# A graph network of four layers: both graph attentions run in one pass over the edges, with a chunked softmax inside the fetch pass

## The chip, the cores and the metric

The kernel runs on one core of a Trainium2 chip. The metric is the device time of one execution in microseconds (us); lower is better. The core has a matrix engine (TensorE, "PE" in the profile, with its weight loads as "PEld"), a vector engine (VectorE, "DVE"), a scalar engine (ScalarE, "ACT"), GpSimd ("POOL"), a queue engine (SyncE, "SP") and 16 DMA engines. On-chip memory is SBUF (128 partitions) and PSUM, which TensorE writes; device memory is DRAM.

## What is computed

A graph of 6250 nodes with 128 features each and 106250 edges `src -> dst`, sorted by `dst`. Four layers follow each other, each ending in a layer norm of `x + layer(x)`. Layers 1 and 2 are the two graph attentions that change here:

```python
# layer 1: 4 heads of 32 channels, attention on both ends of the edge
x_l = x @ W_l + b_l;  x_r = x @ W_r + b_r
m = x_l[s] + x_r[d];  m = where(m >= 0, m, 0.2 * m)
e = einsum('ehc,hc->eh', m, att)
e = exp(e - segment_max(e, d)[d])
alpha = e / segment_sum(e, d)[d]
out = segment_sum(alpha * x_l[s], d) + bias
# layer 2: one head, the score is a sum of two numbers
h = x @ W
e = leaky_relu((h @ att_src)[src] + (h @ att_dst)[dst], 0.2)
# the same softmax over the edges of a dst, out = segment_sum(alpha * h[src], dst) + bias,
# then batch norm over the nodes and relu
```

Layer 0 is a distance-dependent attention over the edges grouped by `src`; layer 3 is two graph convolutions (a weighted sum over the edges of each `dst`, then matmuls). Both stay as they are.

## The kernel before

The edges are put in order of their key (`dst` for layers 1 to 3) by a counting sort in the kernel (`sort_edges`), and padded to 882 tiles of 128 edges. Seven tiles are a group (`G = 7`), 126 groups are a pass (`R = 126`). A tile has its 128 edges on the partitions and its features along the free dimension. The keys of a tile lie within 128 nodes from its first key, so a tile's sum over its edges is a matmul with a one-hot matrix `hot` [edge, node], and its result is added into `acc` [feature, node] at a place that a register holds (`bass.ds(base[j], P)`); to spread a value of a node over its edges is a matmul with the transposed one-hot `hot_t`.

Each attention takes three stages, each with its own block of five engine programs, and a barrier of all engines between them.

1. `edge_scores` (lines 657 to 839, one pass in a rolled loop with 3 buffers): POOL fetches the `src` rows of each tile by an indirect DMA (L722). SP writes each group's rows to DRAM again, in edge order (`spill`, L734). ACT's queue loads the 128 rows of `dst` nodes from each tile's first key (`win`, L695). PE spreads the relative keys (L749) and multiplies `hot_t` with the window (L766, 7 matmuls of 128 columns in layer 1, of one column in layer 2). VectorE compares to get `hot_t` (L784) and computes the scores (layer 1: L807 to L813, four instructions of 896 columns a group).
2. `segment_softmax` (L1082): scores are turned so that a row holds 896 successive edges of a head; scans forward and backward over whole rows give each edge its segment's maximum and sum, and a short scan over the 126 rows carries them from row to row. Nothing else runs beside it.
3. `weighted_sum` with `spill` (L842, a second pass): SP reads the spilled rows back (L875), POOL multiplies them with alpha (L861), ACT makes the one-hots with Square and Relu (L899, L901), PE forms the sums (L985), VectorE adds them into two accumulators in turn, `acc` for even tiles and `sum_odd` for odd ones (L948). An addition waits for the one before last, which is the last one on the same accumulator.

Layer 3 uses `gather_sum` (L988), a pass that also fetches with POOL (L1021), but written out in full on POOL, with 9 buffers and the same matmul and additions (L1077, L1034, L1046).

## Time and profile before

| | us |
|---|---|
| median of 3 runs | 10201.19 (10192.85 to 10206.78) |
| the profiled execution, device time | 10204.72 |
| its span, first to last instruction | 10203.0 |
| POOL busy | 6699.8 (66%) |
| PE busy | 5563.8 (55%) |
| DVE busy | 5427.4 (53%) |
| ACT busy | 1575.8 (15%) |
| mean granted TensorE clock | 0.632 |

The busy shares are means over some twenty stages that follow one another behind barriers, so no engine is the bound of the whole. The question for each stage is which engine, or which chain between engines, sets its length. A matmul of f32 numbers appears in the profile as two records, so 7 matmuls are x14.

### The profile page before, as it was taken

The page shows a single profiled execution, that of the slowest core. Times are in us where ns is not written, and L with a number is a line of the kernel's source. Part 1 is how long each engine was busy: PE and PEld are TensorE (multiplying, and loading weights), DVE is VectorE, ACT ScalarE, POOL GpSimd, SP SyncE. Part 2 cuts the span into 40 slices and gives each one's busy share as a digit, 9 for nine tenths or more (in the row PEclk, how much of TensorE's full clock was granted, in tenths as well). Part 3 has the DMA queues.
Part 4 walks back from the last instruction along what each step waited for, and adds up shares of the span by engine and source line. Part 5 has one row for each costly group of instructions (what it writes and reads, how often), then busy time and mean ns, then how long its engine had stood idle before and what let it go on. Part 6 is the DMA issues. An engine that isn't in the chain of part 4 may idle for free. (4 is left out here: it accounts for less than half of the span.)

```text
span 10203.0 us, 143681 instructions
## 1 busy us (share of the span) xinstructions
PE 5563.8 (55%) x34831; PEld 5013.6 (49%) x34831; DVE 5427.4 (53%) x13782; ACT 1575.8 (15%) x3664; POOL 6699.8 (66%) x6579
## 2 busy tenths in 40 slices
PE   6777747777394666644444663444393333333334
PEld 5666637777274666634443453333373333333333
DVE  7666634444867555546666763333465444444445
ACT  0111111111371111110000550000082000000000
POOL 2777737777263777747776436777674777757774
PEclk9555578888695555565555785555596555565556
DMA  0000047777150000045554433333262111221111
GB/s 8 2 2 2 2 121 210 209 209 209 59 181 8 2 2 2 2 121 156 156 156 131 128 107 88 98 99 98 79 196 64 52 53 52 51 56 53 52 52 47
DMA packets 872097, 859.40 MB, mean 84 GB/s; under 512 B 310368, under 2 KB 703464, under 8 KB 871654
## 3 DMA queue, kind: packets, MB, share of 16 engines
q0 software_dynamic: 211680, 350.82, 13.4%
q1 hardware_dynamic: 279328, 391.67, 12.0%
q10 hardware_dynamic: 381024, 116.23, 4.6%
q8 instruction: 18, 0.29, 0.0%
q14 instruction: 47, 0.39, 0.0%
HBM read 651.02 MB, written 207.06 MB: 84 GB/s over the span
## 5 line engine op out<-in xcount | busy, mean ns | idle before, releaser
L766 PE MATMUL scores_ps_x<-scores_win,scores_hot_t 128*128 128x128 f32 (+1 forms) x5292 | 1094.4, 368 | 1154.2 <-DVE scores_act_m L821 686.7
L766 PEld LDWEIGHTS scores_ps_x<-scores_win,scores_hot_t 128*128 128x128 f32 x5292 | 1035.5, 298 | 1228.0 <-DVE scores_act_m L821 702.7
L1077 PE MATMUL sum_ps_sum<-sum_hot,sum_msg 128*128 128x128 f32 x3528 | 841.5, 431 | 1436.0 <-DVE acc L1046 1297.6
L1077 PEld LDWEIGHTS sum_ps_sum<-sum_hot,sum_msg 128*128 128x128 f32 x3528 | 770.7, 330 | 1507.0 <-DVE acc L1046 1353.0
L722 POOL DMA_INDIRECT scores_rows<-h_table,scores_idx x882 | 916.5, 1039 | 427.5 <-issue 264.5
L416 POOL DMA_INDIRECT payload_dst<-load_dst_pay_slot,load_dst_at_i x882 | 872.3, 989 | 438.4 <-issue 266.9
L416 POOL DMA_INDIRECT payload_src<-load_src_pay_slot,load_src_at_i x882 | 864.2, 980 | 438.2 <-issue 275.6
L722 POOL DMA_INDIRECT scores_rows<-kv_table,scores_idx x882 | 836.3, 948 | 420.6 <-issue 255.6
L1021 POOL DMA_INDIRECT sum_rows<-x_table,dst_other x882 | 846.4, 960 | 376.1 <-issue 268.6
L722 POOL DMA_INDIRECT scores_rows<-xl_table,scores_idx x882 | 844.1, 957 | 372.4 <-issue 268.8
L1021 POOL DMA_INDIRECT sum_rows<-conv_table,dst_other x882 | 846.0, 959 | 349.5 <-issue 268.6
L861 POOL TENSOR_TENSOR sum_msg<-sum_rows,scores 128x896 f32<-128x896 f32 x378 | 642.5, 1700 | 270.2 <-PE sum_ps_sum L985 144.4
L985 PEld LDWEIGHTS sum_ps_sum<-sum_hot,sum_msg 128*128 128x128 f32 x5292 | 626.2, 193 | 186.1 <-issue 122.8
L985 PE MATMUL sum_ps_sum<-sum_hot,sum_msg 128*128 128x128 f32 x5292 | 695.2, 284 | 38.8 <-DVE acc L948 31.9
L792 DVE COPY scores_idx<-dst_other 128x7 int32 (+1 forms) x252 | 44.9, 178 | 1084.4 <-DMA scores_rows<-h_table,scores_idx 686.9
L948 DVE TENSOR_TENSOR acc<-acc,sum_ps_sum 128x128 f32 x1512 | 436.7, 289 | 299.8 <-issue 249.5
L342 PE MATMUL load_src_ps_look<-load_src_running,load_src_one_lo_t 128*128 128x50 f32 x1764 | 503.3, 399 | 0.0
L342 PE MATMUL load_dst_ps_look<-load_dst_running,load_dst_one_lo_t 128*128 128x50 f32 x1764 | 499.0, 413 | 0.0
L1034 DVE TENSOR_TENSOR sum_msg<-sum_rows,dst_weight 128x896 f32<-128x896 f32 x126 | 137.7, 1093 | 649.5 <-DMA sum_rows<-x_table,dst_other 649.5
L1034 DVE TENSOR_TENSOR sum_msg<-sum_rows,unit 128x896 f32<-128x896 f32 x126 | 137.8, 1093 | 648.4 <-DMA sum_rows<-conv_table,dst_other 648.4
L342 PEld LDWEIGHTS load_dst_ps_look<-load_dst_running,load_dst_one_lo_t 128*128 128x128 f32 x1764 | 479.8, 332 | 0.0
L342 PEld LDWEIGHTS load_src_ps_look<-load_src_running,load_src_one_lo_t 128*128 128x128 f32 x1764 | 456.4, 319 | 0.0
(394 smaller groups left out, 13073.8 us busy)
## 6 DMA issues: line engine op xcount, KB each, us to landing
spill<-scores_rows SPq DMA_DIRECT2D x378, 448.0 KB
sum_rows<-spill SPq DMA_DIRECT2D x378, 448.0 KB, 3.4
scores_win<-q_table ACTq DMA_DIRECT2D x882, 64.0 KB
scores_win<-xr_table ACTq DMA_DIRECT2D x882, 64.0 KB
payload_src<-load_src_pay_slot,load_src_at_i POOLq DMA_INDIRECT x882, 2.1
scores_rows<-kv_table,scores_idx POOLq DMA_INDIRECT x882
payload_dst<-load_dst_pay_slot,load_dst_at_i POOLq DMA_INDIRECT x882, 2.1
scores_rows<-xl_table,scores_idx POOLq DMA_INDIRECT x882
```

The costliest lines, as they stand in the source:

```text
L342: pe.matmul(ps_look[:, j, 0:HB], one_lo_t[:, s, j, :], running[:, k, :], start=True, stop=True).then_inc(looked, 1)
L416: pool.indirect_dma_start(o.payload, bass.IndirectOffsetOnAxis(ap=at_i[:, s, j:j + 1].bitcast(U32), axis=0), pay_slot[:, s, j, :], None).t ...
L722: pool.indirect_dma_start(rows[:, s, j, :], None, table, bass.IndirectOffsetOnAxis(ap=idx[:, s, j:j + 1].bitcast(U32), axis=0)).then_inc(g ...
L766: mm = pe.matmul(ps_x[:, j, 0:window_w], hot_t[:, s, j, :], win[:, s, j, :], start=True, stop=True)
L792: dve.tensor_copy(idx[:, s], group(o.other, gi + SLOTS)).then_inc(idx_staged, 1)
L861: eng.tensor_tensor(msg[:, s].rearrange("p g (h d) -> p (g h) d", h=heads), rows[:, s].rearrange("p g (h d) -> p (g h) d", h=heads), over_ ...
L948: dve.tensor_tensor(at, at, ps_sum[:, s, j, :], ALU.add).then_inc(added[s][j], 1)
L985: mm = pe.matmul(ps_sum[:, s, j, :], msg[:, s, j, :], hot[:, s, j, :], start=True, stop=True)
L1021: pool.indirect_dma_start(rows[:, g % deep, j, :], None, table, bass.IndirectOffsetOnAxis(ap=o.other[:, t:t + 1].bitcast(U32), axis=0)).th ...
L1034: dve.tensor_tensor(msg[:, n], rows[:, s], over_tiles(group(alpha, g), D), ALU.mult).then_inc(msg_ready, 1)
L1077: mm = pe.matmul(ps_sum[:, n, j, :], msg[:, n, j, :], hot[:, n, j, :], start=True, stop=True)
```

## The change

One function, `attend`, takes the place of the three stages in layers 1 and 2. It fetches the `src` rows once, keeps a ring of 18 groups of them in SBUF (`RING`), and works on a group twice: when its scores are made (step `g`), and 12 steps later (`LAG = 12`) when the rows are multiplied with alpha and summed. The softmax goes chunk by chunk (`CG = 9` groups, 63 tiles, 14 chunks). Its maximum and its sum run on from chunk to chunk (`run_max`, `run_sum`), and where a node's edges go on into the next chunk, what `acc` holds for that node is scaled by `factor`. Spill and its reading back are gone. The one-hots of both kinds are made on ACT. In layer 1 the matmul takes 132 columns and adds the fetched rows themselves through the identity (7 more matmuls a group), since each table row now carries 4 more numbers (0.2 times the product with `att`, made in `node_tables`); VectorE then has one reduction of 896 columns a group instead of four instructions of that size. In layer 2 the fetched row carries its own score as column 129, so VectorE has two instructions of 7 columns for a group's scores. All additions go into one `acc`, and each waits for the one before it. The rows of segment flags that the scans need are made once after the sort (`rows_by_tile` in place of `rows_by_group` for `dst`). All five programs of `attend` are written out, not looped. Windows are loaded from SP's queue instead of ACT's.

The order on each engine is that of the code. What the prediction rests on:

```diff
+            @block.tensor
+            def _(pe):
+                def expand(g):
+                    pe.wait_ge(hot_t_ready, g + 1)
+                    pe.wait_ge(win_in[g % 3], 16 * G * (g // 3 + 1))
+                    if two_sided:
+                        pe.wait_ge(fetched[g % RING], 16 * G * (g // RING + 1))
+                    if g:
+                        pe.wait_ge(scored, g)
+                    for j in range(G):
+                        bank, at = spot(j)
+                        mm = pe.matmul(ps_x[:, bank, at:at + window_w], hot_t[:, g % 2, j, :], win[:, g % 3, j, :],
+                                       start=True, stop=not two_sided)
+                        if two_sided:
+                            mm = pe.matmul(ps_x[:, bank, at:at + window_w], c.ident[:], rows[:, g % RING, j, :],
+                                           start=False, stop=True)
+                    mm.then_inc(expanded, 1)
+                def sums(g):
+                    pe.wait_ge(hot_ready, g + 1)
+                    pe.wait_ge(msg_ready, g + 1)
+                    pe.wait_ge(added, added_before(g))
+                    for j in range(G):
+                        mm = pe.matmul(ps_sum[:, j, :], rows[:, g % RING, j, 0:D], hot[:, g % 2, j, :], start=True, stop=True)
+                    mm.then_inc(summed, 1)
...
+                for g in range(-1, last_step):
+                    k0, k1, k2 = (chunk_at(g, k) for k in range(3))
+                    if g + 1 < R:
+                        fill_t(g + 1)
+                    if k0 is not None:
+                        turn_scores(k0)
+                    if 0 <= g < R:
+                        expand(g)
+                    if k0 is not None:
+                        turn_edges(k0, 0)
+                    if k2 is not None:
+                        turn_alpha(k2)
+                    if 0 <= g - LAG + 1 < R:
+                        fill_d(g - LAG + 1)
+                    if k1 is not None:
+                        turn_edges(k1, 1)
+                    if 0 <= g - LAG < R:
+                        sums(g - LAG)
+                    if k0 is not None:
+                        turn_carries(k0, 0)
+                    if k1 is not None:
+                        turn_carries(k1, 1)
+                        spread_factor()
...
+            @block.vector
+            def _(dve):
+                def additions(g):
...
+                    for j in range(G):
+                        dve.wait_ge(added, done + j)
+                        at = acc[:, bass.ds(base[j], P)]
+                        dve.tensor_tensor(at, at, ps_sum[:, j, :], ALU.add).then_inc(added, 1)
+                        yield
...
+                for g in range(last_step):
+                    k0, k1, k2 = (chunk_at(g, k) for k in range(3))
+                    adds = additions(g - LAG - 1)
+                    if k1 is not None:
+                        whole_max(k1)
+                    if k2 is not None:
+                        weights(k2)
+                    next(adds, None)
+                    if g < R:
+                        mix_in(g)
+                    next(adds, None)
+                    if k0 is not None:
+                        local_max(k0)
+                    if g < R:
+                        reduce_heads(g)
+                    next(adds, None)
+                    if g < R:
+                        score(g)
+                    if k1 is not None:
+                        local_sum(k1)
+                    next(adds, None)
+                    for _ in adds:
+                        pass
+                    if 0 <= g - LAG < R:
+                        message(g - LAG)
+                    if k0 is not None:
+                        carry_max(k0)
+                    if k1 is not None:
+                        carry_sum(k1)
-        edge_scores(nc, c, by_dst, "scores1", xl_table, D, xr_table, D, spill, 0, scores1, H1, "gat2", {"att": att[:]})
-        segment_softmax(nc, c, by_dst, "softmax1", scores1, H1, None, acc)
-        weighted_sum(nc, c, by_dst, "sum1", acc, scores1, H1, spill=spill)
+        attend(nc, c, by_dst, "attend1", xl_table, LW, xr_table, LW, acc, H1, att[:])
-        edge_scores(nc, c, by_dst, "scores2", h_table, D, a_table, 1, spill, 0, scores2, 1, "gat", {"att": att_src[:]})
-        segment_softmax(nc, c, by_dst, "softmax2", scores2, 1, None, acc)
-        weighted_sum(nc, c, by_dst, "sum2", acc, scores2, 1, spill=spill)
+        attend(nc, c, by_dst, "attend2", h_table, D + 1, a_table, 1, acc, 1, None)
```

`mix_in` is three instructions of 384, 384 and 128 columns in layer 1 and one of 7 in layer 2; `reduce_heads` is one of 896 in layer 1 and nothing in layer 2; `score` is three short ones in layer 1 and one in layer 2; `message` is one of 896. `fill_t` and `fill_d` are two short-stack bf16 matmuls each, of 512 and 384 columns. A chunk's softmax work is spread over three steps: `local_max` (4 scans of 128 columns and 9 other instructions in layer 1, 2 scans and 7 others in layer 2), `carry_max`, `whole_max`, `local_sum` (4 or 2 scans and 4 others), `carry_sum`, `weights`, with PE's transposes between them.

How the order moved, on two engines. TensorE in the score pass of layer 1 before: `scores_ps_x` is the spread window, `scores_ps_rel` the spread keys, both for one group, and the sums of the messages are in another stage.

```order
L766 MATMUL scores_ps_x<-scores_win,scores_hot_t 128x128 x7
L749 MATMUL scores_ps_rel<-const_ident_bf,scores_rel 128x128 x7
```

TensorE in `attend` of layer 1 now, from the end of one group's `expand` to the start of the next one's: `attend_ps_x` is the spread window with the rows, `attend_ps_d` the key differences, `attend_ps_sum` the sums of the group 12 steps back.

```order
L1352 MATMUL attend_ps_x<-attend_win,attend_hot_t 128x132
L1355 MATMUL attend_ps_x<-attend_rows,const_ident 128x132
L1339 MATMUL attend_ps_d<-const_minus_pick,attend_rel 128x512
L1339 MATMUL attend_ps_d<-const_minus_pick,attend_rel 128x384
L1364 MATMUL attend_ps_sum<-attend_hot,attend_rows 128x128 x7
L1330 MATMUL attend_ps_d<-attend_flat,const_ones_minus_lane 128x512
L1330 MATMUL attend_ps_d<-attend_flat,const_ones_minus_lane 128x384
L1352 MATMUL attend_ps_x<-attend_win,attend_hot_t 128x132
```

The sums of an earlier group (L1364) now stand between two expansions (L1352 and L1355, seven pairs) on the same queue.

VectorE in the score pass of layer 1 before, one group: the four passes over 896 columns between two index copies.

```order
L792 COPY scores_idx<-dst_other 128x7
L807 TENSOR_TENSOR scores_prod<-scores_ps_x,scores_rows 128x896
L808 REGISTER_ALU
L809 SCALAR_TENSOR_TENSOR scores_act_m<-scores_prod 128x896
L811 TENSOR_TENSOR scores_prod<-scores_act_m,att 128x896
L813 ISA
L813 TENSOR_REDUCE scores<-scores_prod 128x28
L784 TENSOR_SCALAR scores_hot_t<-scores_ps_rel,const_lane 128x896
```

VectorE in `attend` of layer 1 now, the second half of one step: `attend_sc` is the score, the `ISA` rows are the additions' waits, `attend_rows<-attend_rows,attend_alpha` is the message of the group 12 steps back, and the load of `dst_base` begins the next step.

```order
L1492 SCALAR_TENSOR_TENSOR attend_sc<-attend_red,attend_ps_x 128x4
L1526 ISA
L1526 TENSOR_TENSOR acc<-acc,attend_ps_sum 128x128
L1526 ISA
L1526 TENSOR_TENSOR acc<-acc,attend_ps_sum 128x128
L1526 ISA
L1526 TENSOR_TENSOR acc<-acc,attend_ps_sum 128x128
L1526 ISA
L1526 TENSOR_TENSOR acc<-acc,attend_ps_sum 128x128
L1508 TENSOR_TENSOR attend_rows<-attend_rows,attend_alpha 128x7x128
L1513 TENSOR_LOAD dst_base
```

The message (L1508) now stands behind the score of the newest group and behind four additions, which go into `acc` one after the other.

## Rows read from the trace of the kernel before

**Rows 1.** Stretches of layers 1 and 2: busy time by engine, clock, DMA share, GB/s

```profile
4453.00:5580.00 1127.00, 518.11 (x2646) 456.70 (x2646) 694.35 (x760) 24.99 (x126) 844.14 (x882) 0.58 0.51 155
5580.00:5700.00 120.00, 16.55 (x68) 12.60 (x68) 105.72 (x87) 15.74 (x13) 8.28 (x4) 0.51 0.00 0
5700.00:6017.00 317.00, 288.26 (x2016) 222.94 (x2016) 212.66 (x885) 247.12 (x253) 213.95 (x126) 0.96 0.59 183
6145.00:7350.00 1205.00, 493.54 (x2646) 459.90 (x2646) 465.86 (x760) 24.96 (x126) 916.51 (x882) 0.50 0.37 97
7350.00:7397.00 47.00, 6.92 (x26) 4.08 (x26) 33.02 (x38) 4.86 (x4) 2.07 (x1) 0.50 0.00 1
7397.00:7716.00 319.00, 288.44 (x2016) 222.94 (x2016) 215.83 (x886) 246.92 (x252) 212.32 (x126) 0.96 0.59 182
sum 3135.00, PE 1611.81 PEld 1379.17 DVE 1727.44 ACT 564.59 POOL 2197.26; mean PE 268.63 PEld 229.86 DVE 287.91 ACT 94.10 POOL 366.21
```

**Rows 2.** Timeline of a stretch of the gather pass (start us, us)

```profile
9502.26 0.95 POOL L1021 DMA_INDIRECT sum_rows<-conv_table,dst_other  x1 [0.30 <-issue]
9502.52 3.35 PE L1077 MATMUL sum_ps_sum<-sum_hot,sum_msg 128*128 128x128 f32 x14 [5.89 <-DVE sum_msg L1034]
...
9503.51 0.95 POOL L1021 DMA_INDIRECT sum_rows<-conv_table,dst_other  x1 [0.30 <-issue]
...
9509.92 1.09 DVE L1034 TENSOR_TENSOR sum_msg<-sum_rows,unit 128x896 f32<-128x896 f32 x1 [5.05 <-DMA sum_rows<-conv_table,dst_other]
9510.95 0.29 DVE L1046 TENSOR_TENSOR acc<-acc,sum_ps_sum 128x128 f32 x1
...
9511.16 0.28 DVE L1046 TENSOR_TENSOR sum_odd<-sum_odd,sum_ps_sum 128x128 f32 x1
...
9511.30 1.00 PE L1077 MATMUL sum_ps_sum<-sum_hot,sum_msg 128*128 128x128 f32 x3 [5.43 <-DVE acc L1046]
```

**Rows 3.** Timeline of the sum pass of layer 1

```profile
5702.37 0.92 PE L975 MATMUL sum_ps_diff<-const_minus_pick,sum_rel_rows 8*128 8x512 bf16 x2 [4.95 <-DMA sum_rel_rows<-rel_rows_dst]
...
5900.86 0.55 PE L975 MATMUL sum_ps_diff<-const_minus_pick,sum_rel_rows 8*128 8x512 bf16 x2
5900.98 0.29 DVE L948 TENSOR_TENSOR acc<-acc,sum_ps_sum 128x128 f32 x1 [0.20 <-DVE acc L948]
...
5901.34 1.83 PE L985 MATMUL sum_ps_sum<-sum_hot,sum_msg 128*128 128x128 f32 x14
```

**Rows 4.** Timeline of the score passes, layer 1 and layer 2

```profile
5000.81 3.32 ACTq L695 DMA_DIRECT2D scores_win<-xr_table  x7
...
6905.05 3.15 PE L766 MATMUL scores_ps_x<-scores_win,scores_hot_t 128*128 128x1 f32 x14 [5.58 <-DVE scores_act_m L821]
```

**Rows 5.** Groups by line: mean ns, idle before, releaser

```profile
L948 DVE TENSOR_TENSOR acc<-acc,sum_ps_sum 128x128 f32 x1512 | 436.7, 289 | 299.8 <-issue 249.5 <-DVE acc L948 50.3
L1424 DVE TENSOR_TENSOR x_nodes<-x_nodes,update_rs 128x640 f32 x30 | 23.4, 822 | 1.8
```

**Rows 6.** Timeline of the softmax of layer 1: short instructions in a chain

```profile
5598.05 0.15 DVE L1171 COPY softmax_last<-acc 126x1 f32<-126x1 f32 x1
...
5598.31 0.37 PE L1126 MATMUL softmax_ps_row<-const_ident,softmax_last 126*4 126x126 f32 x1 [10.04 <-DVEq L1175]
...
5598.79 0.40 DVE L1182 TENSOR_TENSOR_SCAN softmax_chain_row<-softmax_r_neg,softmax_ps_row 4x126 f32<-4x126 f32 x1 [0.37 <-PE softmax_ps_row L1126]
```

**Rows 7.** Stretches of layer 0's score pass: columns as in rows 1

```profile
1600.00:1700.00 100.00, 77.24 (x544) 74.33 (x545) 40.05 (x57) 16.27 (x34) 75.60 (x81) 0.80 0.72 208
1821.00:1823.00 2.00, 1.42 (x8) 1.32 (x7) 1.24 (x3) 0.57 (x1) 1.70 (x2) 0.50 0.47 114
1823.00:1825.00 2.00, 2.00 (x11) 2.00 (x11) 1.86 (x3) 0.30 (x2) 1.39 (x3) 0.50 1.03 297
1825.00:1827.00 2.00, 2.00 (x13) 2.00 (x12) 0.43 (x1) 0.00 (x0) 1.52 (x2) 0.60 0.76 211
1827.00:1829.00 2.00, 2.00 (x23) 2.00 (x22) 0.00 (x0) 0.03 (x1) 1.56 (x2) 1.00 0.77 218
```

More of the change, by code:

```diff
@@ L30 @@
 CB = 5
+CG = 9
+NCH = R // CG
+CT = CG * G
+RING = 2 * CG
+LAG = 12
 NC = NB // CB
@@ L132, in __init__ @@
         self.rel = sb("rel", [P, T])
-        self.rel_bf = sb("rel_bf", [P, T], BF16)
         self.base = sb("base", [1, R * 8], I32)
         self.weight = sb("weight", [P, T])
-        self.start = sb("start", [R, W])
-        self.end = sb("end", [R, W])
-        self.has_start = sb("has_start", [1, R])
-        self.has_end = sb("has_end", [1, R])
+        if by_tile:
+            self.rel_flat = nc.dram_tensor(f"rel_flat_{name}", [R, 2, W], BF16).ap()
+            self.flags = nc.dram_tensor(f"flags_{name}", [T, 4, P], F32).ap()
+        else:
+            self.rel_bf = sb("rel_bf", [P, T], BF16)
+            self.start = sb("start", [R, W])
+            self.end = sb("end", [R, W])
+            self.has_start = sb("has_start", [1, R])
+            self.has_end = sb("has_end", [1, R])
 def constants(nc, keep):
@@ L545, in spread_row, with scaled, _ @@
     return vec.rearrange("(o n) -> o n", o=1).to_broadcast([P, n])
+def scaled(nc, name, out, vec, factor):
+    with stage(nc, name) as st:
+        done = st.sem("done")
+        with nc.Block() as block:
+            @block.vector
+            def _(dve):
+                dve.tensor_scalar(out[:], vec[:], factor, None, ALU.mult).then_inc(done, 1)
+                dve.wait_ge(done, 1)
 def transpose_weights(nc, c, name, pairs):
@@ L565, in _, with node_tables @@
                 dve.wait_ge(copied, len(pairs))
-def node_tables(nc, c, name, x, weight, bias, out_w, tables, dots=None):
+def node_tables(nc, c, name, x, weight, bias, out_w, tables, places=None, dots=()):
     with stage(nc, name) as st:
-        xs, xt, y = st.sb("xs", [P, 2, CB, D]), st.sb("xt", [P, 2, CB, D]), st.sb("y", [P, 2, CB, out_w])
-        prod, dot = st.sb("prod", [P, CB, D]), st.sb("dot", [P, 2, CB])
+        places = places or [(0, 0, out_w)]
+        y_w = max(c0 + w for _, c0, w in tables)
+        xs, xt, y = st.sb("xs", [P, 2, CB, D]), st.sb("xt", [P, 2, CB, D]), st.sb("y", [P, 2, CB, y_w])
+        prod = st.sb("prod", [P, CB, D])
         ps_t, ps_y = st.ps("t", [P, 8, P]), st.ps("y", [P, CB, 512])
@@ L577, in node_tables @@
         stored = [st.sem(f"stored{s}") for s in range(2)]
-        n_st = len(tables) + (dots is not None)
+        n_st, n_y = len(tables), len(places)
         with nc.Block() as block:
```

488 lines of the change are left out of this document (454 added, 34 removed).

## The prediction

> **What bounds it now.** I read the stretches of the two layers first, then the timeline inside them, because the page's busy shares mix some twenty stages. Layers 1 and 2 take 3135 us of the 10203 us span [rows 1]. The two score passes take 1127 and 1205 us, and what sets them is POOL: 882 indirect DMAs each, and the timeline of a pass of this kind shows one every 1.25 us (9502.26 to 9503.51), 0.95 busy and 0.30 of its own issue [rows 2]. So a group of 7 costs 8.75 us whatever the others do; PE, at 518 of 1127 us, and VectorE, at 694, have room. The sum passes take 317 and 319 us with PE busy 288 of them at a clock of 0.96. The softmax stages take 120 and 47 us, where VectorE alone works. The promise of the change is plain: one fetch pass, with the other 803 us of the layers beside it.
>
> **What a step of attend costs, layer 1.** I looked for what must follow what between one group and the next, and the order of the two engines gives a closed circle. PE holds `expand(g)`, then `sums(g-12)`, then the fill for a later group, then `expand(g+1)`. `sums(g-12)` waits for `message(g-12)`, which VectorE has at the very end of its step g, behind `mix_in(g)`, and that waits for `expand(g)`. The lag of 12 steps frees the data but not the queues: while PE works VectorE waits, and the other way round, but for the first addition, the register load and some chunk work. A step is the sum of the two.
>
> PE's part: 7 sums of 128 columns take 3.35 us at the lower level of the clock [rows 2] and 1.83 us at full [rows 3]; the fill takes 0.92 or 0.55 us [rows 3]; `expand` has 14 such matmuls of 132 columns, so twice the sums and 3% more, 6.9 or 3.7 us. Together 11.1 us at 1.2 GHz, 6.1 us at 2.4 GHz.
>
> VectorE's part. An instruction of 128 columns takes 0.289 us and one of 640 takes 0.822 us [rows 5], one of 896 takes 1.09 [rows 2]: about 0.155 plus 1.04 ns a column. Independent ones follow each other 0.08 us sooner than they end (additions 0.21 apart, 9510.95 and 9511.16 [rows 2]). `mix_in`: two of 384 columns at 0.48 and one at 0.29, 1.25 us. `reduce_heads` 1.05. `score` three short ones, 0.35. `message` 1.09. The additions are where the old trace warns. They went to two accumulators in turn; where one met its own predecessor, the trace has 0.20 us of idle before it, named "DVE acc L948" [rows 3], 50.3 us over the passes [rows 5]. With one accumulator a back-to-back addition starts 0.29 + 0.20 = 0.49 us after the last. The first is under PE's work; two, between other instructions, cost 0.21 each; the last four cost 3 x 0.49 + 0.21 = 1.7 us. Sum: 1.25 + 1.05 + 0.35 + 1.09 + 0.4 + 1.7 = 5.85 us. The handovers are 0.29 us from VectorE to PE (9511.01 to 9511.30 [rows 2]) and 0.11 us back (5598.68 to 5598.79 [rows 6]), 0.4 us.
>
> A step is then 6.1 + 6.25 = 12.4 us at the full clock and 11.1 + 6.25 = 17.4 at the lower one, both over POOL's 8.75. POOL, 18 groups deep, will sit waiting for `summed`.
>
> **Which clock.** In the gather pass, PE pauses some 5 us between its bursts and runs its 7 matmuls in 3.35 us, the lower level [rows 2]. In layer 0's score pass a long burst shows the way up: it begins within 1821 to 1823 at 0.50, still has 0.50 at 1825, 0.60 in the next stretch and 1.00 from 1827 on [rows 7], some 5 us late. `attend`'s burst of 11 us comes after nearly 6 us of VectorE's work, so it should start low. 5 us at the lower level do 45% of it, the rest takes 0.55 x 6.1 = 3.4 us, together 8.4 and a step of 14.6. The fill that follows `expand`, and bursts whose first part is still at full, take something off; I use 14.0 us.
>
> The Trainium skill, "TensorE: Matmul & The Clock Gate", section "HAM oscillation — how this bites in real kernels", says that matmul bursts parted by long waits begin cold again each time. Rows 7 show the same beginning but also the rise inside a burst, and layer 0's pass, with PE busy 77% of the time, had 0.80 on average. If the page's case held for whole bursts, the time would be that of the all-low rival below; by the rows it is the sum here.
>
> **Layer 2.** `expand` is 7 matmuls of one column, which took 3.15 us at the lower clock because the weights must still be loaded [rows 4]; at full I take the ratio of the sums, 1.7 us. PE: 3.35 + 0.92 + 3.15 = 7.4 us low, 4.1 us full. VectorE: 0.2 for the two short ones beside the additions, five spacings of 0.49, 0.21 and a message of 1.09, 3.95 us; handovers 0.4. A step is 11.8 or 8.4 us. Layer 2's score pass never left 0.50 [rows 1], and a part of each burst here is the same one-column work. The sums and the fill before it are 4.3 us of dense work, so I expect some rises late in the burst: 10.3 us.
>
> **The ends and the chunks.** The first 12 steps have no message and no sums, and POOL's pace holds: 12 x 8.75 + 3 = 108 us. The last 13 have no expansion: seven chained additions 3.15, message 1.09, sums 3.35, handovers 0.4: 8.0 us, 104 us. Memset of `acc` and start 7 us.
> A chunk's work lies mostly on the circle. A scan of 126 elements takes 0.40 us, a tiny copy 0.15 [rows 6], each with about 0.04 in a chain. Layer 1: `local_max` is 4 scans (1.75), a pass over 512 columns and one over 256 (0.9), 7 short ones (1.35): 4.0 us. `local_sum` 4 scans, two of 256 and two copies: 3.05. PE's transposes, about 0.5 for 128 columns and 0.37 for short ones [rows 6], come to 3.5 us, with 0.5 us of the carries uncovered: 11 us a chunk. `whole_max` and `weights` are covered by `expand` (6.9 or 3.7 us); without that cover they would cost 6 us more a chunk, 84 us in all. Layer 2, with half the scans: 6.5 us. Times 14: 154 and 91 us.
>
> **The sum.** Layer 1: 108 + 114 x 14.0 + 104 + 154 + 7 = 1969 us, against 1564 now (1127 + 120 + 317). Layer 2: 108 + 114 x 10.3 + 104 + 91 + 7 = 1484, against 1571. Together +318 us.
> Around them: the flag rows after the sort (14 scans of 128 columns, some copies of 896, 1.8 MB written, small key loads) about 28 us; the products with `att` in `node_tables`, four instructions of 640 columns more every 4 us, partly beside PE, about 18; an extra stage 4. That is +50 us. Window loads on SP cost 3.32 us a group to issue [rows 4], less than a step and nearly three groups ahead: nothing. Writing programs out rather than looping them I put at nothing: POOL's written-out gather holds the same 0.95 + 0.30 [rows 2]; for PE and VectorE no row shows it.
> 10203 + 318 + 50 = 10571 us of span. The profiled execution's time stands 1.7 us over its span and 3.5 us over the median of the runs, so the median should be 10203 + 368 - 2 = 10569; I say 10570.
>
> **Rivals.**
> - *All at the full clock.* Steps of 12.4 and, with POOL's pace as the floor, 8.8 us; the last steps 6.5 us, chunks 9.5 and 3.5 us. Layer 1 is 108 + 1414 + 84 + 133 + 7 = 1746, layer 2 108 + 1003 + 84 + 49 + 7 = 1251, the kernel 10203 - 138 + 50 = 10115. For it: the sum passes run at 0.96. Against: their pauses are well under 1 us. It decides the sign when layer 1's step is under 10.8 us with layer 2's as forecast, or under 12.8 with layer 2 at POOL's pace. Chance 0.07.
> - *The pass overlaps after all*, and POOL's 882 x 1.25 = 1103 us sets each layer: 1103 + 84 + 7 = 1194 twice, 10203 - 747 + 50 = 9506. It needs PE and VectorE to work side by side, each group's PE part of at most 8.75 us hidden behind the other's; the order of the queues speaks against it. Chance 0.03.
> - *All at the lower clock*, 17.4 and 11.8 us a step: layer 1 2380, layer 2 1655, the kernel 10203 + 900 + 50 = 11153. For it: the gather and layer 2's score pass (0.50 to 0.58). Against: bursts there are under 5 us. Chance 0.10, with waits that I don't see (code loading, late row loads) that lead halfway there.
> - *Additions as cheap as before*, 0.32 us apart instead of 0.49: 0.5 us a step off in layer 1, 0.85 in layer 2, 10570 - 154 = 10416. It lies in the forecast's own range.
>
> The forecast's case has 0.80, its own range 10350 to 10800. The bounds of the clock reach from 10115 to 11153; the range for 8 in 10 is 10220 to 10880. What this measurement can tell from no change is about 0.2%, 20 us. Faster by more than that: 0.10. Within it: 0.02. Slower: 0.88.
>
> **What would show it.** The stretch of layer 1 should be near 1970 us and of layer 2 near 1480; POOL should be busy about 840 us in each and wait for the sums (L1364). PE and VectorE should hardly overlap: PE idle before L1364 should name the message L1508, and VectorE idle before L1472 should name the expansion. Additions on L1526 should start 0.49 us apart. The clock in layer 1 should lie between 0.5 and 0.8, and a step should take 13 to 15 us. It is wrong if the clock stays up, if the circle is open somewhere, or if an instruction costs much more than its like in these rows.

## The result, and the profile after

The kernel after takes 10474.85 us (median of 4 runs, 10463.23 to 10478.1), the kernel before 10202.35 us beside it. The ratio is 1.0266 (95% interval 1.0249 to 1.0284): slower by 2.7%, 272 us. The profiled execution has a span of 10461.5 us against 10203.0.

Of these 258 us the two layers have 215: layer 1 takes 1887 us for 1564, layer 2 takes 1463 for 1571 [rows 1]. What lies around them has 43. First the two stretches of the kernel after, columns as in rows 1:

```profile
4475.80:6362.50 1886.70, 1131.06 (x6048) 945.68 (x6048) 910.45 (x2666) 504.19 (x547) 836.87 (x882) 0.72 0.26 66
6511.50:7974.80 1463.30, 967.58 (x4228) 757.24 (x4228) 571.50 (x1924) 499.41 (x547) 886.64 (x882) 0.56 0.23 43
```

Both POOL (837 of 1887 us) and VectorE (910) stand idle for half of layer 1, and PE has 1131. No engine fills it, so a chain between engines must. The page's costliest groups name it:

```profile
L1288 POOL DMA_INDIRECT attend_rows<-xl_table,dst_other x882 | 836.9, 949 | 1005.9 <-PE attend_ps_sum L1364 634.2
L1364 PE MATMUL attend_ps_sum<-attend_hot,attend_rows 128*128 128x128 f32 x3528 | 835.6, 430 | 934.2 <-DVE attend_rows L1508 929.8
...
L1526 DVE TENSOR_TENSOR acc<-acc,attend_ps_sum 128x128 f32 x1764 | 507.0, 287 | 788.5 <-PE attend_ps_sum L1364 612.3
```

POOL waits for the sums, the sums wait 930 us for the message (L1508), and VectorE waits for PE; the last number of each row is that wait over both layers, but for POOL's, which is layer 1's. PE's timeline of two steps of layer 1 (start us, us) shows one turn of the circle after another; the rows left out are expansion matmuls:

```profile
5280.52 3.32 PE L1364 MATMUL attend_ps_sum<-attend_hot,attend_rows 128*128 128x128 f32 x14 [4.95 <-DVE attend_rows L1508]
5283.78 0.55 PE L1330 MATMUL attend_ps_d<-attend_flat,const_ones_minus_lane 2*128 2x512 bf16 x2
5284.25 0.49 PE L1352 MATMUL attend_ps_x<-attend_win,attend_hot_t 128*128 128x132 f32 x2
...
5293.09 3.33 PE L1364 MATMUL attend_ps_sum<-attend_hot,attend_rows 128*128 128x128 f32 x14 [4.94 <-DVE attend_rows L1508]
5296.35 0.92 PE L1330 MATMUL attend_ps_d<-attend_flat,const_ones_minus_lane 2*128 2x512 bf16 x2
5297.20 0.81 PE L1352 MATMUL attend_ps_x<-attend_win,attend_hot_t 128*128 128x132 f32 x2
...
5307.78 3.33 PE L1364 MATMUL attend_ps_sum<-attend_hot,attend_rows 128*128 128x128 f32 x14 [4.95 <-DVE attend_rows L1508]
```

Each burst begins with sums at the lower level (3.33 us). In the first step the clock is up when the fill begins (0.55), and the whole expansion runs at full, to 5287.6. In the second it is still down (0.92) and rises only some 7.5 us into the burst. So in most stretches of plain steps (steps without chunk work) 12.6 and 14.7 us take turns, 13.6 in the mean. VectorE in the same burst's pause:

```profile
5302.39 1.22 DVE L1472 SCALAR_TENSOR_TENSOR attend_mix<-attend_ps_x,att 128x384 f32<-128x384 f32 x3 [5.55 <-PE attend_ps_x L1355]
5303.52 0.28 DVE L1526 TENSOR_TENSOR acc<-acc,attend_ps_sum 128x128 f32 x1
5303.72 1.08 DVE L1483 TENSOR_REDUCE attend_red<-attend_mix 128x28 f32<-128x896 f32 x1
5304.71 0.28 DVE L1526 TENSOR_TENSOR acc<-acc,attend_ps_sum 128x128 f32 x1
5304.91 0.31 DVE L1492 SCALAR_TENSOR_TENSOR attend_sc<-attend_red,attend_ps_x 128x12 f32<-128x12 f32 x3
5305.13 1.55 DVE L1526 TENSOR_TENSOR acc<-acc,attend_ps_sum 128x128 f32 x4
5306.59 1.09 DVE L1508 TENSOR_TENSOR attend_rows<-attend_rows,attend_alpha 128x896 f32<-128x896 f32 x1
```

It starts 0.1 us after the expansion and ends 0.1 us before the sums, 5.3 us; four additions take 1.55 us, so they start 0.42 us apart. In layer 2 plain steps take about 9.4 or 10.9 us, not strictly in turn; here the sums of three successive steps, 9.42 and 10.89 us apart:

```profile
7126.35 3.32 PE L1364 MATMUL attend_ps_sum<-attend_hot,attend_rows 128*128 128x128 f32 x14 [2.78 <-DVE attend_rows L1508]
...
7135.77 3.33 PE L1364 MATMUL attend_ps_sum<-attend_hot,attend_rows 128*128 128x128 f32 x14 [3.15 <-DVE attend_rows L1508]
...
7146.66 3.33 PE L1364 MATMUL attend_ps_sum<-attend_hot,attend_rows 128*128 128x128 f32 x14 [2.77 <-DVE attend_rows L1508]
```

For the account below, the first mixing (layer 1) or addition of scores (layer 2) of step 12 and that of step 125, the last with an expansion:

```profile
4609.65 1.22 DVE L1472 SCALAR_TENSOR_TENSOR attend_mix<-attend_ps_x,att 128x384 f32<-128x384 f32 x3 [5.14 <-PE attend_ps_x L1355]
...
6245.59 1.22 DVE L1472 SCALAR_TENSOR_TENSOR attend_mix<-attend_ps_x,att 128x384 f32<-128x384 f32 x3 [3.32 <-PE attend_ps_x L1355]
...
6627.26 0.17 DVE L1478 TENSOR_TENSOR attend_red<-attend_ps_x,attend_rows 128x7 f32<-128x7 f32 x1 [6.19 <-DMA attend_rows<-h_table,dst_other]
...
7865.45 0.17 DVE L1478 TENSOR_TENSOR attend_red<-attend_ps_x,attend_rows 128x7 f32<-128x7 f32 x1 [1.39 <-PE attend_ps_x L1352]
```

### The profile page after: what moved, and what is told of

Its sections match the earlier page's. It is cut to its first block and busy times, and to the rows that moved or that the text cites. A ratio compares the mean times of both kernels' runs of the same rounds, so it can differ in the third digit from the quotient of the medians.

```text
span 10461.5 us, 139214 instructions
## 1 busy us (share of the span) xinstructions
PE 6048.5 (58%) x35687; PEld 5333.4 (51%) x35687; DVE 5243.0 (50%) x15051; ACT 2010.1 (19%) x3984; POOL 6207.2 (59%) x6327
## 5 line engine op out<-in xcount | busy, mean ns | idle before, releaser
L1219 PE MATMUL sum_ps_sum<-sum_hot,sum_msg 128*128 128x128 f32 x3528 | 841.4, 431 | 1431.8 <-DVE acc L1188 1362.5
L1219 PEld LDWEIGHTS sum_ps_sum<-sum_hot,sum_msg 128*128 128x128 f32 x3528 | 770.6, 330 | 1502.8 <-DVE acc L1188 1415.6
L1288 POOL DMA_INDIRECT attend_rows<-xl_table,dst_other x882 | 836.9, 949 | 1005.9 <-PE attend_ps_sum L1364 634.2
L1364 PE MATMUL attend_ps_sum<-attend_hot,attend_rows 128*128 128x128 f32 x3528 | 835.6, 430 | 934.2 <-DVE attend_rows L1508 929.8
L1288 POOL DMA_INDIRECT attend_rows<-h_table,dst_other x882 | 886.6, 1005 | 751.6 <-POOLq L77 328.0
L1364 PEld LDWEIGHTS attend_ps_sum<-attend_hot,attend_rows 128*128 128x128 f32 x3528 | 770.2, 330 | 1070.4 <-issue 837.8
L1526 DVE TENSOR_TENSOR acc<-acc,attend_ps_sum 128x128 f32 x1764 | 507.0, 287 | 788.5 <-PE attend_ps_sum L1364 612.3
L1352 PE MATMUL attend_ps_x<-attend_win,attend_hot_t 128*128 128x132 f32 (+1 forms) x3528 | 748.9, 321 | 69.2 <-DVE attend_sc L1500 33.7
L1352 PEld LDWEIGHTS attend_ps_x<-attend_win,attend_hot_t 128*128 128x128 f32 x3528 | 647.4, 255 | 206.4 <-issue 190.4
L898 PE MATMUL scores_ps_len<-const_ident,scores_length 128*128 128x128 f32 x1764 | 332.6, 363 | 215.3 <-ACT scores_hidden L845 215.3
```

The source lines that it names most:

```text
L898: mm = pe.matmul(ps_len[:, j, :], length[:, s, j:j + 1].to_broadcast([P, P]), c.ident[:], start=True, stop=True)
L1219: mm = pe.matmul(ps_sum[:, n, j, :], msg[:, n, j, :], hot[:, n, j, :], start=True, stop=True)
L1288: pool.indirect_dma_start(rows[:, g % RING, j, :], None, table, bass.IndirectOffsetOnAxis(ap=o.other[:, t:t + 1].bitcast(U32), axis=0)).th ...
L1352: mm = pe.matmul(ps_x[:, bank, at:at + window_w], hot_t[:, g % 2, j, :], win[:, g % 3, j, :], start=True, stop=not two_sided)
L1364: mm = pe.matmul(ps_sum[:, j, :], rows[:, g % RING, j, 0:D], hot[:, g % 2, j, :], start=True, stop=True)
L1526: dve.tensor_tensor(at, at, ps_sum[:, j, :], ALU.add).then_inc(added, 1)
```

## The experiments

Every run is compared with the kernel before on the same chip; its ratio is to that. The kernel before took 10196.7 us beside e1 to e4, 10182.3 beside e5 to e7 and 10177.0 beside e8 and e9, against 10202.35 at the result. So a plain difference of two medians carries up to 25 us of that; where it matters, the difference by the ratios stands beside it (difference of the ratios times 10202).

### e1: VectorE one step ahead, so that the circle opens

```diff
-last_step = R + LAG + 1
+last_step = R + LAG
 for g in range(last_step):
-    adds = additions(g - LAG - 1)
+    adds = additions(g - LAG)
     ...
-    next(adds, None)   # before mix_in, before reduce_heads, before score, before the rest
-    if 0 <= g - LAG < R:
-        message(g - LAG)
+    if 0 <= g - LAG + 1 < R:
+        message(g - LAG + 1)
```

> Edit: VectorE multiplies the message of group g-11 instead of g-12 at the end of its step, and all seven additions of g-12 follow the scores of g; PE's order stays. So sums(g-12) finds its message ready when expand(g) is done, and runs while VectorE mixes and reduces g. Theory (closed circle through the queues): PE and VectorE now work side by side, and the step falls to the largest of POOL's 8.75 us, PE's part (6 us at the full clock, 11 at the lower) and VectorE's 5.3 plus handovers. With the clock mostly up: layer 1 about 1103 + 12 last steps of 7.4 + 10 = 1200 us instead of 1887, layer 2 the same instead of 1463, so 10475 - 950 = 9525 us. With the clock down in layer 1, 114 steps of 11.3 us, layer 1 is 1490 and the kernel 9815. I forecast 9600. Rival (the step is set elsewhere, by gathers, windows or the chunks' chain): the step stays at 12 to 14 us, the two or three additions that lay under PE's work now add about 0.8 us a step, and the time is 10500 to 10650.

Measured: 9889.86 us, ratio 0.9696 (0.968 to 0.9712). Layer 1 takes 1433 us and layer 2 takes 1340:

```profile
4481.60:5914.30 1432.70, 968.28 (x6048) 802.63 (x6048) 955.56 (x2666) 504.16 (x547) 883.21 (x882) 0.79 0.34 87
6064.80:7404.80 1340.00, 970.80 (x4228) 764.61 (x4228) 585.39 (x1924) 500.43 (x547) 869.38 (x882) 0.57 0.25 47
```

A piece of its timeline, PE and VectorE:

```profile
5277.46 1.83 PE L1364 MATMUL attend_ps_sum<-attend_hot,attend_rows 128*128 128x128 f32 x14
...
5278.13 1.09 DVE L1483 TENSOR_REDUCE attend_red<-attend_mix 128x28 f32<-128x896 f32 x1
...
5280.08 2.81 DVE L1526 TENSOR_TENSOR acc<-acc,attend_ps_sum 128x128 f32 x7 [0.52 <-issue]
...
5280.26 0.39 PE L1352 MATMUL attend_ps_x<-attend_win,attend_hot_t 128*128 128x132 f32 x2
...
5284.00 1.80 PE L1364 MATMUL attend_ps_sum<-attend_hot,attend_rows 128*128 128x128 f32 x14 [0.40 <-issue]
```

The sums run beside the reduction, the expansion beside the additions, and the sums wait for nothing on VectorE. PE has no long pause here, and the granted clock is 1.00 from 5280 to 5320 us. The same instructions in another order take 585 us less: the closed circle is shown, and the rival is out. The plain step is even under POOL's 8.75, at 6.9 us. But my 9600 was missed by 290 us. Messages that stand 6.9 us apart in plain steps show where it went:

```profile
5229.65 1.08 DVE L1508 TENSOR_TENSOR attend_rows<-attend_rows,attend_alpha 128x896 f32<-128x896 f32 x1
...
5242.60 1.08 DVE L1508 TENSOR_TENSOR attend_rows<-attend_rows,attend_alpha 128x896 f32<-128x896 f32 x1
...
5264.74 1.08 DVE L1508 TENSOR_TENSOR attend_rows<-attend_rows,attend_alpha 128x896 f32<-128x896 f32 x1
...
5282.81 1.08 DVE L1508 TENSOR_TENSOR attend_rows<-attend_rows,attend_alpha 128x896 f32<-128x896 f32 x1
```

Here they are 13.0, 22.1 and 18.1 us apart: the three steps with chunk work. The clock falls in them too: 0.69 from 5229 to 5246 us and 0.59 from 5246 to 5265. My sum for e1, 1200 us a layer, had no term for them.

### e5: the chunk work placed anew, on top of e1

```diff
 # PE
-    turn_edges(k0, 0); turn_alpha(k2)             # behind expand(g)
+    turn_carries(k1, 0); turn_edges(k2, 1)
     fill_d(g - LAG + 1)
-    turn_edges(k1, 1)
     sums(g - LAG)
-    turn_carries(k0, 0); turn_carries(k1, 1); spread_factor()
+    turn_edges(k0, 0); turn_carries(k2, 1); spread_factor(); turn_alpha(k2)
 # VectorE, each under its k0, k1 or k2
-    whole_max(k1); weights(k2); mix_in(g); local_max(k0); reduce_heads(g); score(g); local_sum(k1)
+    mix_in(g); reduce_heads(g); score(g); local_max(k0); whole_max(k1); carry_sum(k2); weights(k2)
     additions; message
-    carry_max(k0); carry_sum(k1)
+    carry_max(k0); local_sum(k1)
 # ACT: exponents(k1) behind the one-hot of the sums instead of ahead
```

> On top of e1. In e1 a step without chunk work takes 6.9 us in layer 1, the three steps with it 12.9, 22.5 and 18: 33 us a chunk above three plain steps, where the kernel after shows 8. Edit: no computation changes, only its place: VectorE does each piece of chunk work after the scores of its step (so the expansion of the next group can start), local_sum moves behind the message, carry_sum and the weights into the third step; PE turns edges and carries behind the next expansion or behind the sums; ACT makes the one-hot before the exponents. Theory (what is left above POOL's pace in e1 is PE and VectorE waiting for each other in the chunk steps): three chunk steps take about 42 us instead of 54 in layer 1 and 32 instead of 43 in layer 2; 9 steps then take 84 and 80 us, near POOL's 78.75. 14 chunks: 12 x 14 + 10 x 14 = 300 us less than e1: 9590 us. Rival (the chunk's own VectorE work of about 17 us is the bound, not its place): no more than 50 us less than e1, 9840.

Measured: 9703.29 us, ratio 0.9527 (0.9513 to 0.9542), 187 us less than e1 (172 by the ratios). So place counts, not only amount, but less than the 300 us that I forecast: by the starts of the messages the three chunk steps take some 11.6, 12.4 and 18.1 to 18.8 us, so the second has lost 10 us and the third nothing. What POOL did (shortest, median and longest fetch in ns; first and last start):

```profile
L1288 POOL DMA_INDIRECT attend_rows<-xl_table,dst_other x882: 938/944/1866, 4479.4 to 5659.4; - x177
L1288 POOL DMA_INDIRECT attend_rows<-h_table,dst_other x882: 940/944/1865, 5958.9 to 7111.8; - x177
its engine sat idle before it (us, times) until:
...
  PE attend_ps_sum L1364: 28.6, 12
```

In both layers together POOL waits 29 us for the sums, where the kernel after has 815. The fetches of layer 1 span 1180 us, 1.34 us each; the stage goes on for 148 us behind the last one.

### e8: sums and additions handed over in halves, the message earlier, on top of e5

```diff
 # PE, sums(g)
-    pe.wait_ge(added, added_before(g))
+    pe.wait_ge(added, added_before(g) - 3 if g else 1)
     for j in range(G):
+        if j == 4:
+            mm.then_inc(half_summed, 1)
+            pe.wait_ge(added, added_before(g))
 # VectorE, additions(g)
-    dve.wait_ge(summed, g + 1)
+    dve.wait_ge(half_summed, g + 1)   # and summed before tile 4
 # the message ahead of the additions, except under k2
```

> On top of e5. There the last fetch of layer 1 starts 1180 us into the stage, 1.34 us a fetch, and POOL waits for the sums in only 29 us of it; the stage ends 148 us later, its last groups 7.4 us apart: message, sums and additions one behind the other. Edit: the sums of a group are released to VectorE bank by bank (four tiles, then three) and wait for the additions of the group before likewise, and the message goes before the additions except in the third chunk step. Theory (after e5 a layer is POOL's fetches and this tail): a last group takes about 4.3 us (2.8 of additions, 1.1 of message, handovers) instead of 7.4, 36 us a layer: 9703 - 72 = 9630 us. Rival (POOL isn't the bound before the tail, VectorE's or PE's order is): the loosened waits gain in the steady part too, over 120 us in all, 9580 or less. Other rival: the extra semaphores cost as much as they give, 9700.

Measured: 9568.45 us, ratio 0.9405 (0.9389 to 0.942), the best version here: 6% faster than before, 8.4% faster than after by the ratios.

```profile
L1289 POOL DMA_INDIRECT attend_rows<-xl_table,dst_other x882: 940/944/1797, 4472.7 to 5605.7; - x177
L1289 POOL DMA_INDIRECT attend_rows<-h_table,dst_other x882: 940/944/1833, 5869.4 to 7007.3; - x177
```

Layer 1 ends at 5716.8, 111 us behind its last fetch (148 in e5), layer 2 at 7080.4, 73 us (106): 70 us of tail gone, as forecast. The fetches too got closer, 1133 us for 1180 and 1138 for 1153, 62 us. The kernel is 135 us faster than e5 (124 by the ratios), where 72 were forecast and over 120 given to the rival: the tail was right, and the rival's number came too. Its reason, waits in the steady part, has at most half of this: in layer 1 the fetches themselves took 29 us less (0.973 us for 1.006 in the mean, see the last section), of the 47 by which they got closer. With 1103 us as the floor of 882 fetches at 1.25, what is left is 30 to 35 us of fetching and the tails.

### e2: PE kept busy in its pause

```diff
+def keep_busy(g):
+    for _ in range((18 if two_sided else 12) if g % CG >= 3 and g < R else 0):
+        pe.matmul(ps_s[:, 0:P], c.ident[:], c.ident[:], start=True, stop=True)
     if 0 <= g - LAG < R:
+        keep_busy(g)
         sums(g - LAG)
```

> Edit: in the six of nine steps without chunk work PE runs matmuls of the identity, 18 in layer 1 and 12 in layer 2, in the time in which it waits for the message (4.95 and about 3 us); nothing reads their result. Theory (the clock is a term of the step): PE's granted clock stays at full through these steps, the sums take 1.8 us instead of 3.3, and the slow half of the steps (14.7 us) becomes like the fast (12.5) or better: about 1.7 us less in 76 steps of each layer, 10475 - 260 = 10215 us. Rival (clock of no weight; the added matmuls only take time): at the lower level 18 of them take 8.1 us and 12 take 5.4, 3.2 and 2.4 us beyond the idle time, so 10475 + 425 = 10900 us.

Measured: 10148.03 us, ratio 0.995 (0.9934 to 0.9967), 327 us less than after.

```profile
4491.50:6207.70 1716.20, 1282.99 (x8856) 1107.48 (x8856) 910.25 (x2666) 504.50 (x547) 837.69 (x882) 0.84 0.29 73
6355.30:7678.30 1323.00, 1047.33 (x6100) 874.04 (x6100) 572.17 (x1924) 500.16 (x547) 860.54 (x882) 0.71 0.25 47
```

PE of this run, a plain step:

```profile
5248.56 4.29 PE L1369 MATMUL attend_ps_s<-const_ident 128*128 128x128 f32 x36
5253.58 1.80 PE L1364 MATMUL attend_ps_sum<-attend_hot,attend_rows 128*128 128x128 f32 x14 [0.73 <-issue]
```

Useless work makes the kernel faster: the step is 11.06 us, the same in nearly every plain step of layer 1, with sums of 1.80. It is 2.5 us under the mean of 13.6, more than my 1.7, since the sums too run at full. The clock is a term of the step, and worth about 2.5 us of it in layer 1.

### e3 and e9: two accumulators, without and with a busy PE

```diff
-at = acc[:, bass.ds(base[j], P)]
+at = (acc, odd)[j % 2][:, bass.ds(base[j], P)]   # waits for the addition before last
-RING = 2 * CG
+RING = 14                                        # the second accumulator needs the space
```

> Edit: additions go to two accumulators in turn, as in the old passes; for the space the ring of rows is 14 groups deep instead of 18. An addition of both at the end (about 7 us a layer) and one more scaling a chunk. Theory (additions in a chain, 0.42 us apart, lie on the circle): they start 0.21 us apart, three spacings of layer 1 and five of layer 2 a step: 0.63 x 127 = 80 us and 1.05 x 127 = 133 us, less 20 of new work, so 10475 - 190 = 10285 us. Rival (additions covered): 10475 + 15 us. If the shorter ring makes steps wait for rows, the idle time before the expansion shows it.

Measured: 10383.71 us, ratio 1.0182 (1.0165 to 1.0199), 91 us less than after; I had 190.

```profile
4494.90:6395.80 1900.90, 1236.11 (x6048) 1031.25 (x6048) 891.20 (x2682) 504.28 (x547) 845.93 (x882) 0.70 0.26 66
```

Layer 2, now 1371 us, gains 92. Layer 1 loses 14, although PE now waits 4.30 us for the message of a step, not 4.95. PE's busy time grew by 105 us at the same count of matmuls: the clock takes back what VectorE gives. The plain step shows it: most of them now take 13.64 us, where 12.6 and 14.7 took turns before, and the mean is the same.

> The edits of e2 (PE kept busy) and e3 (two accumulators, ring of 14) together, on the kernel after. e3 alone gained 92 us in layer 2 and lost 14 in layer 1, although VectorE's part of a step was 0.6 us shorter there: the granted clock went from 0.72 to 0.70 and PE's busy time from 1131 to 1236 us. Theory (the shorter pause was given back by the clock, which rose later in the burst): with PE kept busy the step falls by the whole 0.63 us, 11.1 to 10.5, 80 us of layer 1; layer 2, at 9.8 us a step in e2, falls to near POOL's pace, 90 us: 10148 - 170 = 9980 us. Rival (the ring of 14 or the second accumulator costs layer 1 what they bring, whatever the clock): layer 1 stays within 20 us of e2's 1716, and the time is 10060.

Measured: 10098.76 us, ratio 0.9929 (0.9913 to 0.9946), 49 us less than e2 (21 by the ratios); I had 170. The time ahead of layer 1 differs between the two profiled executions (layer 1 starts at 4491.5 us in e2 and at 4473.0 here), so the layers' own stretches say more:

```profile
4473.00:6130.30 1657.30, 1296.10 (x8856) 1115.68 (x8856) 891.46 (x2682) 504.26 (x547) 861.59 (x882) 0.84 0.32 76
```

With the clock held at 0.84, two accumulators bring layer 1 59 us (1716 to 1657) where they brought nothing before. The plain step is 10.7 us for 11.05: the gain is there, but half of the 0.6 us that the theory had. So it is borne out in direction and not in size, and e3's loss was not the ring or the second accumulator by themselves. In layer 2 they bring only 10, and there the shorter ring may show, in VectorE's waits in the steps from 6400 to 7480 us (us in total, times, longest):

```profile
DVE attend_red L1485 <- DMA attend_rows<-h_table,dst_other: 177.9, 50, 5.1
```

e2 has 13.2 us on the same wait in the like part, 6475 to 7570. The two effects were not parted, since the second accumulator leaves no room for 18 groups.

### e4: layer 1 without the seven identity matmuls

```diff
-mm = pe.matmul(..., win[:, g % 3, j, :], start=True, stop=not two_sided)
-if two_sided:
-    mm = pe.matmul(..., c.ident[:], rows[:, g % RING, j, :], start=False, stop=True)
+mm = pe.matmul(..., win[:, g % 3, j, :], start=True, stop=True)
```

> Edit: the seven identity matmuls that add the fetched rows to the windows in layer 1's expansion are left out (so the scores of layer 1 are of the windows alone); layer 2 is as in the kernel after. Theory: PE's part of a layer 1 step is shorter by 7 matmuls, 1.6 us at full clock, 3.3 at the lower; but the burst is then too short for the clock to come up as often. If the clock keeps its 0.73, layer 1 loses 126 x 1.65 = 208 us: 10267. If it falls to 0.5, a step is 3.35 + 0.92 + 3.45 + 5.7 = 13.4 us against 13.7 now, 35 us: 10440. I forecast 10380, with a clock near 0.6 in layer 1. Rival (expansion not on the path): no change, 10475.

This kernel leaves the fetched rows out of layer 1's scores, so its output is another; its fetches, sums and additions are the same in number.

Measured: 10327.75 us, ratio 1.0126 (1.0109 to 1.0143), 147 us less than after.

```profile
4474.60:6228.60 1754.00, 1002.72 (x4284) 778.65 (x4284) 911.29 (x2666) 504.06 (x547) 838.59 (x882) 0.62 0.28 71
```

Layer 1 loses 133 us, between the 35 of a clock gone down and the 208 of a clock kept; it fell from 0.72 to 0.62. The expansion is on the path, and 29% of PE's matmuls in the layer (6048 records to 4284) are worth 1.06 us a step (133 by 126), less than the 1.6 that they take at full.

### e6: the change in layer 2 alone

```diff
-attend(nc, c, by_dst, "attend1", xl_table, LW, xr_table, LW, acc, H1, att[:])
+edge_scores(...); segment_softmax(...); weighted_sum(...)   # layer 1 as before
```

> Edit: layer 1 is as before (score pass, softmax, sum pass over the spill), layer 2 as in the change; the stage that makes the rows of the sort runs in both forms, about 30 us more than either kernel. Theory (the change is worth the sum of its stretches: layer 2 took 1463 us after and 1571 before, the tables 7 us more, the flag rows some us): 10202 - 108 + 7 + 40 = 10141 us, faster than before by 0.6%. Rival (the layers' times hang on what ran before them, by the clock or by queues): layer 2 is off by more than 30 us from 1463.

Measured: 10148.97 us, ratio 0.9964 (0.995 to 0.9977). Layer 2 takes 1463.50 us behind the old layer 1, with PE busy 968.20, and 1463.30 behind the new, with 967.58. The change is a sum of its stretches: it pays in layer 2 and loses in layer 1.

### e7: chunks of seven groups

```diff
-CG = 9
+CG = 7
-RING = 2 * CG
+RING = 18
```

> Edit: CG = 7 instead of 9, so 18 chunks of 7 groups instead of 14 of 9; the ring stays 18 groups and the lag 12. Theory (chunk work lies on the circle; the steps of the kernel after show 8 us a chunk in layer 1 and 7.5 in layer 2): four more chunks cost 62 us, 10475 + 62 = 10537. By the prediction's terms, 11 and 6.5 us, it would be 70: 10545; these two are not told apart. Rival (chunk work is covered, as e5 may suggest where it has room): within 15 us of 10475.

Measured: 10559.74 us, ratio 1.0367 (1.0351 to 1.0383), 85 us more than after (103 by the ratios).

```profile
4482.50:6433.80 1951.30, 1164.71 (x6120) 975.07 (x6120) 977.77 (x2886) 506.13 (x559) 835.97 (x882) 0.71 0.27 64
```

65 us for four more chunks in layer 1, and 25 in layer 2, which takes 1488: 16 and 6 us for each further one. Chunk work is on the circle; "covered" is out. Its price in layer 1 is no constant. From one chunk to the next the mixings stand about 129.8 us apart with nines, which is 7.1 us over nine plain steps of 13.63; with sevens they stand 102.4, 104.8 or 106.9 us apart, which is 7.0 to 11.5 us over seven. So it is not only the four further chunks that cost: many of the others cost more too. The three distances go with different orders of the two kinds of step around the chunk; that this order is the cause was not tried by itself.

## Why the prediction was right

The forecast was 10570 us, the result is 10475: slower, as forecast, and inside the range of the forecast's case (10350 to 10800), but by 272 us where 368 were forecast. Its terms against the rows above, in us. The measured step times 113 is the plain term, the chunks have what is left between step 12 and step 125 (1635.9 and 1238.2 us), and the ends are the rest of the stretches. The steps of 12 of the 14 chunks lie between step 12 and step 125; the first chunk's lie in the row above, the last one's in the row below:

| term | layer 1 said | measured | layer 2 said | measured |
|---|---|---|---|---|
| start and first 12 steps | 115 | 134 | 115 | 116 |
| 113 plain steps | 1582 (14.0) | 1540 (13.6) | 1164 (10.3) | 1153 (10.2) |
| chunks | 154 (14 x 11) | 96 (12 of them) | 91 (14 x 6.5) | 86 (12 of them) |
| last expansion to the end | 118 | 117 | 114 | 109 |
| sum | 1969 | 1887 | 1484 | 1463 |

The parting of plain steps and chunks is not sharp: by the mean of all 77 plain steps between the two (13.71 and 10.33 us) the chunks have 87 and 71 us.

**The closed circle** was right, and it is the whole result: L1364 waits for L1508 for 930 us, and e1, which changes no work, takes 585 us away. "The pass overlaps after all" (9506) was out for this order of the queues, but e8 shows that the algorithm can get there: 9568.

**The clock** was right as a mechanism. Rows 7 and the pauses of rows 2 led me to a burst that starts low and rises some 5 us late; it rises 3.3 or 7.5 us late in turn, and the granted clock is 0.72 in the mean, within my 0.5 to 0.8. The two kinds of step I did not foresee; that their mean, 5.4 us, is near the 5 us read from another stage is in part luck. So is layer 2's plain step: 10.3 us was chosen between 8.4 and 11.8 with no row to weigh it, and its steps are of two kinds as well. The rival *all at the full clock* fits e2's step, 11.06 us, not its own 12.4: at full the two together were over by 1.3 us, of which VectorE's part and the handovers have 0.8. In layer 2 an expansion at full clock took 1.72 us, at the lower 3.15; I had 1.7 and 3.15:

```profile
7096.36 1.72 PE L1352 MATMUL attend_ps_x<-attend_win,attend_hot_t 128*128 128x1 f32 x14
...
7108.61 3.15 PE L1352 MATMUL attend_ps_x<-attend_win,attend_hot_t 128*128 128x1 f32 x14
```

The Trainium skill, "TensorE: Matmul & The Clock Gate", section "HAM oscillation — how this bites in real kernels", has each burst begin cold behind a long wait. The sums at 3.33 us behind 4.95 us of waiting agree, and so does e2, where the wait is filled and they take 1.80.

**VectorE's part** was mis-sized: 5.85 us and 0.4 of handovers were said, 5.3 and 0.2 came. The handover of 0.29 us was misread: rows 2 name the addition L1046 as what PE waited for, and that ended at 9511.24 us, 0.06 before PE's start at 9511.30, not the message that ended at 9511.01. Additions in a chain are 0.42 us apart, not 0.49, 0.2 us over the last four; the rest is that independent instructions overlap a little at each of some ten borders. With PE's part at 8.2 (12.57 and 14.69, each less the 5.43 from the expansion's end to the sums; I had 8.4) the plain step is 13.6, and my rounding of 14.6 to 14.0 hid half of this. That is 42 us of the 82 that layer 1 is under its forecast.

**A chunk** was the other mis-sized term: 11 us were said, 8.0 came (96 us by 12). In layer 2 it was 7.1 for 6.5 (5.9 by the other parting above), so that row's fit, 86 for 91, compares 12 chunks with 14. The sum took the scans of `local_max` and `local_sum` and 3.5 us of PE's transposes. The scans are there: `local_max` takes 4.2 us, 5211.91 to 5216.10, `local_sum` 3.4, 5232.92 to 5236.28. PE's transposes are mostly not on the path: the turn of the edges runs while VectorE goes on with L1545 and the reduction:

```profile
5215.29 0.47 PE L1381 MATMUL attend_ps_s<-const_ident,attend_edge 126*2 126x126 f32 x2 [4.82 <-DVEq L1544]
...
5215.32 0.43 DVE L1545 TENSOR_TENSOR attend_mf<-attend_mf,attend_mb 126x256 f32<-126x256 f32 x1
```

**The first 12 steps** took 19 us more than was said: the first chunk falls into them, and the mixings of steps 9 to 11 start 16.6 and 17.0 us apart instead of 8.75. **Around the layers** 50 us were said, 43 came. **Additions as cheap as before** would have given 10416 by my sum; e3 gave 10384, but only through layer 2, so that rival's working for layer 1 was wrong where the clock answers. The sum of *all at the lower clock* has a slip: its own terms give 2357 us for layer 1 (108 + 114 x 17.4 + 104 + 154 + 7), not 2380, which changes no reading.

## What to carry to other kernels

A lag in the data is no overlap. Write the queues of two engines side by side and look for a place where each waits for the last thing that the other does in a step; here moving one product and seven additions by one step was worth 5.6% of the kernel. When an engine pauses between bursts, price its work at both clock levels: a saving on the other engine can be given back by the clock (e3), and filling the pause can be cheaper than shortening it (e2). After opening a circle expect the next one at once, in the work done only every few steps (e1, e5), and then in the tail (e8).

## What the runs showed of the hardware

The plain step of layer 1 in the kernel after settles into a pattern of two, 12.6 and 14.7 us, with identical work and the same pause of 4.95 us before either burst: the clock rises 3.3 us into one and 7.5 us into the next. e3, whose pauses are 4.1 to 4.3 us, has no such pattern.

A fetch of POOL is not always 0.94 us. In layer 1 of e5, 82 of the 882 take more than 1.2 us, about 1.6 in the middle, and each of them starts while a message of VectorE runs, whose two inputs are both in SBUF. POOL and VectorE:

```profile
5062.13 0.94 POOL L1288 DMA_INDIRECT attend_rows<-xl_table,dst_other  x1 [0.30 <-issue]
5063.38 1.63 POOL L1288 DMA_INDIRECT attend_rows<-xl_table,dst_other  x1 [0.30 <-issue]
...
5063.10 1.08 DVE L1507 TENSOR_TENSOR attend_rows<-attend_rows,attend_alpha 128x896 f32<-128x896 f32 x1
```

Which of the two starts first decides. In layer 1 of e5, 94 fetches start while a message runs and 82 of them are long; 46 are under way when a message starts, and none is. The reduction there (L1482, 896 columns too, with one input in SBUF) has 49 fetches starting in it, and none is long. The kernel before has no such message, and shows the same: in layer 2's score pass 123 fetches start while L817 runs, a product of two tiles in SBUF, and 121 of them are long, while none of the 125 that start in L784, which reads PSUM, is.

The mean fetch of layer 1 is 1.006 us in e5 and 0.949 after, 50 us over 882; e8, which moved the message, has a mean of 0.973 (858.17 us by 882). The Trainium skill, "SBUF — State Buffer", section "Who interferes with whom", says that a VectorE instruction with two SBUF inputs contends with a GpSimd instruction that reads SBUF. The counts fit, if a fetch counts as one that reads (its row numbers lie in SBUF). The same section infers that making a DMA's descriptors is not held up by such an instruction; here the fetches are held up, whatever part of them it is. No run changed the message alone, so the cause rests on these counts and not on an experiment.
